# A recommender tower: two low parts made by accumulating DMAs, one more pair split, both ends reordered

## The edit

Items 1 and 3 of layer 2 (`G` before) become kind `A`, and item 2 (`WHOLE` before) becomes `G`. For an `A` item ScalarE also writes the negated rounding into a buffer `added`, and a DMA of GpSimd adds the product to it. TensorE takes these two lows just before the tail of that layer, in the middle of the next chunk. The rings of buffers are counted by a new class, since the numbers of items no longer divide evenly. At the start, the store and the rotations of chunk 0 no longer wait for the low weights, the pairs are copied in order 0 to 9 instead of 7, 8, 9, 0 to 6, and ScalarE issues the store and rotations of chunk 1. In the last chunk the sum of layer 2 is kept three items earlier. In the first block of the small network the passes of the dense inputs come after all others.

```diff
+LAST_KEEP_PLACE = 2
...
-KINDS2 = [V, G, WHOLE, G, V, WHOLE, G, G, V, G]
+KINDS2 = [V, A, G, A, V, WHOLE, G, G, V, G]
...
+HI_RING = Ring(SPLIT, HIS)
+LO_RING = Ring((V, G), LOS)
...
+        added = sb("added", [P, len(ADDED), 2, CHUNK], F32R)
...
         def wait_lo(eng, c, k):
-            kind = items_of(c)[k][2]
+            _, j, kind = items_of(c)[k]
+            if kind == A:
+                eng.wait_ge(s_added[j], 16 * (c + 1))
+                return
...
             def replicate(n, parity):
-                for j in list(range(HEAD2, I1)) + list(range(HEAD2)):
+                start = isinstance(n, int) and n == 0
+                for j in range(I1) if start else list(range(HEAD2, I1)) + list(range(HEAD2)):
...
+                    if isinstance(n, int) and n == 1 and j >= HEAD2:
+                        sp.wait_ge(s_prod, upto(c, at(c, 1, j)))
...
-            sp.wait_ge(s_wlo, 1)
             store_rows(sp, 0, 0)
             rotations(sp, 0, 0)
+            sp.wait_ge(s_wlo, 1)
+            sp.wait_ge(s_rot, 16)
             replicate(0, 0)
-            store_rows(sp, 1, 1)
-            rotations(sp, 1, 1)
+            sp.wait_ge(s_store, 32 * 2)
...
+            def add_product(c, q, k):
+                j = items_of(c)[k][1]
+                pool.wait_ge(s_minus, upto(c, k, (A,)))
+                pool.nop(nofuse=True)
+                pool.dma_start(added[:, ADDED.index(j), :, :].rearrange("p a n -> p (a n)").bitcast(F32),
+                               product_of(q, c, k).rearrange("p a n -> p (a n)"), accum_op=ALU.add) \
+                    .then_inc(s_added[j], 16)
...
+                keep_place = at(c, 2, 0) + (LAST_KEEP_PLACE if items is LAST_ITEMS else KEEP_PLACE)
...
             def round_hi(c, q, k):
...
+                if kind == A:
+                    wait_past(act, s_added_used, len(ADDED) * c)
+                    nc.scalar.activation(added[:, ADDED.index(j), :, :], product_of(q, c, k), ACT.Copy,
+                                         scale=-1.0).then_inc(s_minus, 1)
...
+            def added_passes(c):
+                for n, j in enumerate(ADDED):
+                    row = split_row(2, j)
+                    pe.wait_ge(s_added[j], 16 * (c + 1))
+                    for i in range(2):
+                        last = nc.tensor.matmul(ps_z2[:, :], w_hi[:, row, i, :], added[:, n, i, :], start=False,
+                                                stop=False)
+                    last.then_inc(s_added_used, 1)
...
+                    if (layer, j) == (2, HEAD2):
+                        added_passes(c - 1 if k < at(c, 2, 0) else c)
...
-            pe.wait_ge(s_dense_lo, 2)
...
+                if start:
+                    pe.wait_ge(s_dense_lo, 2)
+                    for m in range(M1):
+                        dense(m, cols)
```

More of the change, by code:

```diff
@@ L85 @@
 F32R = mybir.dt.float32r
-WHOLE, V, G = "whole", "V", "G"
+WHOLE, V, G, A = "whole", "V", "G", "A"
+SPLIT = (V, G, A)
 KINDS1 = [V, G, WHOLE, G, V, G, WHOLE, G, V, WHOLE]
-KINDS2 = [V, G, WHOLE, G, V, WHOLE, G, G, V, G]
+KINDS2 = [V, A, G, A, V, WHOLE, G, G, V, G]
 MID = "TT0T000"
@@ L109 @@
 NI = len(ITEMS)
-NS = count(ITEMS, (V, G))
-STORED = (WHOLE, G)
+NS = count(ITEMS, SPLIT)
+STORED = (WHOLE, G, A)
 NP = count(ITEMS, STORED)
@@ L114 @@
 SPLIT1, SPLIT2 = ([j for _, j, kind in layer if kind != WHOLE] for layer in (LAYER1, LAYER2))
-ALL = (WHOLE, V, G)
+ALL = (WHOLE, V, G, A)
+ADDED = [j for _, j, kind in LAYER2 if kind == A]
+assert all(j < HEAD2 for j in ADDED) and A not in KINDS1
 assert KINDS1[STACKED] != WHOLE and KINDS2[STACKED] != WHOLE
-assert Q % 2 == 0 and NP * Q % PRODS == 0 and NS * Q % HIS == 0 and NS * Q % LOS == 0 and len(TAIL) == 3
+assert Q % 2 == 0 and len(TAIL) == 3
 assert 2 * H1 <= len(SPLIT1) * 2 * S and M1 * H2 <= len(SPLIT2) * 2 * S
@@ L169, in back, with __init__, turn, slot @@
         c, k = c - 1, len(items_of(c - 1))
+class Ring:
+    def __init__(self, kinds, buffers):
+        self.kinds, self.turns = kinds, count(ITEMS, kinds) * Q
+        rounds = -(-self.turns // buffers)
+        short = rounds * buffers - self.turns
+        self.slots = [i for n in range(rounds)
+                      for i in range(buffers - ((n + 1) * short // rounds - n * short // rounds))]
+        assert len(self.slots) == self.turns and short <= rounds
+    def turn(self, q, c, k):
+        own = count(items_of(c)[:k], self.kinds)
+        if isinstance(c, int) and c < 0:
+            return own
+        return (before(c if isinstance(c, int) and c == 0 else Q + q, self.kinds) + own) % self.turns
+    def slot(self, q, c, k):
+        return self.slots[self.turn(q, c, k)]
+    def user_before(self, q, c, k):
+        turn, n = self.turn(q, c, k), 1
+        while self.slots[(turn - n) % self.turns] != self.slots[turn]:
+            n += 1
+        return back(c, k, n, self.kinds)
+PROD_RING = Ring(STORED, PRODS)
+HI_RING = Ring(SPLIT, HIS)
+LO_RING = Ring((V, G), LOS)
 def rows_of(j):
@@ L280, in dlrm_tower @@
         s_log = sem("s_log")
+        s_minus = sem("s_minus")
+        s_added = {j: sem(f"s_added{j}") for j in ADDED}
+        s_added_used = sem("s_added_used")
         s_used = sem("s_used")
@@ L312, in wait_lo, with wait_split_free @@
         def wait_lo(eng, c, k):
-            kind = items_of(c)[k][2]
+            _, j, kind = items_of(c)[k]
+            if kind == A:
+                eng.wait_ge(s_added[j], 16 * (c + 1))
+                return
             eng.wait_ge(s_lov if kind == V else s_log, upto(c, k, (kind,)))
-        def wait_split_free(eng, c, k, buffers):
-            past = back(c, k, buffers, (V, G))
+        def wait_split_free(eng, c, q, k, ring):
+            past = ring.user_before(q, c, k)
             if past:
                 eng.wait_ge(s_used, upto(*past))
[L323 to L332, removed]
         def product_of(q, c, k):
@@ L337, in product_of @@
                 return ps_v[:, :, :]
-            return prod[:, slot_of(q, c, k, STORED, PRODS), :, :]
+            return prod[:, PROD_RING.slot(q, c, k), :, :]
         def make_lo(eng, op, c, q, k, done):
-            eng.wait_ge(s_hi, upto(c, k, (V, G)))
-            wait_split_free(eng, c, k, LOS)
-            low, high = lo[:, split_slot(q, c, k, LOS), :, :], hi[:, split_slot(q, c, k, HIS), :, :]
+            eng.wait_ge(s_hi, upto(c, k, SPLIT))
+            wait_split_free(eng, c, q, k, LO_RING)
+            low, high = lo[:, LO_RING.slot(q, c, k), :, :], hi[:, HI_RING.slot(q, c, k), :, :]
             product = product_of(q, c, k)
@@ L389, in replicate @@
                 c = n - 1
-                for j in list(range(HEAD2, I1)) + list(range(HEAD2)):
+                start = isinstance(n, int) and n == 0
+                for j in range(I1) if start else list(range(HEAD2, I1)) + list(range(HEAD2)):
                     if (not isinstance(n, int) or n > 0) and (2, j) in [x[:2] for x in items_of(c)]:
                         sp.wait_ge(s_prod, upto(c, at(c, 2, j)))
+                        sp.nop(nofuse=True)
+                    if isinstance(n, int) and n == 1 and j >= HEAD2:
+                        sp.wait_ge(s_prod, upto(c, at(c, 1, j)))
                         sp.nop(nofuse=True)
@@ L526, in step @@
                 mine = [k for k, (_, _, kind) in enumerate(items) if kind == G]
-                start, summed = 3, SUM_PLACE
+                start, summed = GATHER_PLACE, SUM_PLACE
                 fields = list(QUARTERS[i]) if tile is not None else []
-                for n, k in enumerate(mine):
+                for k, (_, _, kind) in enumerate(items):
+                    if kind == A:
+                        add_product(c, q, k)
+                    if kind != G:
+                        continue
+                    n = mine.index(k)
                     if n == summed and (not isinstance(c, int) or c > 0):
@@ L567, in _, with wait_prod_free @@
         def _(dve):
-            def wait_prod_free(c, k):
+            def wait_prod_free(c, q, k):
                 if items_of(c)[k][2] == V:
@@ L574, in wait_prod_free @@
                     return
-                past = back(c, k, PRODS, STORED)
+                past = PROD_RING.user_before(q, c, k)
                 if past is None:
@@ L605, in product @@
                 out = product_of(q, c, k)
-                wait_prod_free(c, k)
+                wait_prod_free(c, q, k)
                 if layer == 0:
@@ L636, in step @@
                 items = items_of(c)
+                keep_place = at(c, 2, 0) + (LAST_KEEP_PLACE if items is LAST_ITEMS else KEEP_PLACE)
                 for k, (layer, j, kind) in enumerate(items):
-                    if k == at(c, 2, 0) + KEEP_PLACE and items is not FIRST_ITEMS:
+                    if k == keep_place and items is not FIRST_ITEMS:
                         keep(*((t, q - 1) if q else (t - 1, Q - 1)), upto(c, at(c, 2, I1 - 1)))
@@ L744, in round_hi @@
                 act.wait_ge(s_prod, upto(c, k))
```

(45 more changed lines are left out.)

## What the kernel has to compute

```python
x0 = xk = e                                        # (2048, 39, 16)
for W, b in layers:                                # three, 128 maps each
    z = relu(einsum('bhd,bkd,hks->bsd', x0, xk, W) + b)
    xk, direct = z[:, :64], z[:, 64:]              # last layer: all of z is direct
h = concat([sum_d(concat(directs)), dense_ctx])    # (2048, 272)
y = relu(relu(h @ W1 + b1) @ W2 + b2) @ W3
```

## Where the time went without the edit

| what | before |
|---|---|
| time, median of 3 | 2443.02 us (2440.56 to 2444.78) |
| the profiled execution: time, span | 2445.76 us, 2444.0 us |
| TensorE (PE) busy, share of the span | 2348.0 us, 96% |
| VectorE (DVE) busy | 2256.9 us, 92% |
| GpSimd (POOL) busy | 2081.5 us, 85% |
| ScalarE (ACT) busy | 1376.4 us, 56% |
| DMA moved | 466.71 MB, mean 191 GB/s |
| mean granted TensorE clock, share of full speed | 0.997 |
| chain that ended last | PE 81%, POOL 6%, issue 5%, DVE 4% |

### One profiled run, no edit

One profiled execution on the slowest core, in us unless ns is written; L12 is line 12 of the kernel. 1 busy time (PEld: TensorE's weight loads), 2 busy tenths in 40 slices (PEclk: granted clock), 3 DMA queues, 4 the chain that ended last, 5 costly groups with the idle time before them and its releaser, 6 DMA issues.

```text
span 2444.0 us, 35439 instructions
## 1 busy us (share of the span) xinstructions
PE 2348.0 (96%) x8280; PEld 1538.0 (63%) x8280; DVE 2256.9 (92%) x2137; ACT 1376.4 (56%) x1520; POOL 2081.5 (85%) x1364
## 2 busy tenths in 40 slices
PE   0699999999999999999999999999999999999989
PEld 0366666666666666666666666666666666666656
DVE  0599999999999999999999999999999999999982
ACT  1355555656555565655556565555656555565555
POOL 7599889899999998998999899989989999976660
PEclk9899999999999999999999999999999999999999
DMA  2767767767766776776676667767767766776640
GB/s 67 207 199 208 193 188 209 206 197 208 206 200 190 211 202 195 207 204 200 190 210 203 189 212 209 190 192 212 203 194 210 208 200 188 209 202 194 203 123 0
DMA packets 166936, 466.71 MB, mean 191 GB/s; under 512 B 53483, under 2 KB 67947, under 8 KB 159258
## 3 DMA queue, kind: packets, MB, share of 16 engines
q1 hardware_dynamic: 133850, 349.03, 52.1%
q10 hardware_dynamic: 13020, 111.62, 11.8%
q0 software_dynamic: 19968, 5.15, 2.6%
HBM read 455.78 MB, written 9.84 MB: 191 GB/s over the span
## 4 chain that ended last, share of the span: by engine, by line
PE 81%; POOL 6%; issue 5%; DVE 4%; SPq 2%; DMA 2%; ACT 1%; DVEq 0%; ACTq 0%; POOLq 0%
PE ps_z L852 32%; PE ps_z L894 29%; PE ps_z L868 17%; POOL emb L486 3%; POOL lo L347 2%; SPq L405 2%; DMA x0rep<-x0rows 2%; DVE prod L618 1%; PE ps_x L844 1%; DVE prod L598 1%; DVE ps_v L618 1%; ACT hi L746 1%; DVE lo L347 0%; PE ps_z L984 0%; PE ps_z L949 0%
## 5 line engine op out<-in xcount | busy, mean ns | idle before, releaser
L347 POOL TENSOR_TENSOR lo<-prod,hi 128x1024 fp32r<-128x1024 f32 x576 | 1375.5, 2399 | 145.9 <-ACT hi L746 104.2
L618 DVE TENSOR_TENSOR prod<-x0rep,maps 128x1024 f32<-128x1024 f32 x896 | 1063.0, 1214 | 20.4 <-DMA x0rep<-x0rows 16.1
L852 PE MATMUL ps_z<-prod,w_sb 128*128 128x512 f32 (+1 forms) x2176 | 1010.1, 594 | 12.5 <-DVE prod L598 12.5
L746 ACT ACTIVATE hi<-prod 128x1024 fp32r<-128x1024 f32 x576 | 610.2, 1059 | 468.8 <-DVE prod L618 452.1
L894 PE MATMUL ps_z<-hi,w_lo 128*128 128x512 f32 x1792 | 763.8, 426 | 14.2 <-ACT hi L746 7.8
L486 POOL DMA_INDIRECT emb<-tbl,ids_sb x624 | 597.0, 957 | 143.8 <-issue 123.7
L894 PE MATMUL ps_z<-hi,w_hi 128*128 128x512 f32 x1792 | 709.4, 396 | 0.0
L868 PE MATMUL ps_z<-lo,w_hi 128*128 128x512 f32 x1792 | 691.9, 467 | 8.2 <-DVE lo L347 4.4
L852 PEld LDWEIGHTS ps_z<-prod,w_sb 128*128 128x128 f32 (+1 forms) x2176 | 412.2, 190 | 362.8 <-issue 307.2
L746 ACT ACTIVATE hi<-ps_v 128x1024 fp32r<-128x1024 f32 x384 | 392.8, 1023 | 243.1 <-DVE ps_v L618 230.2
L618 DVE TENSOR_TENSOR ps_v<-x0rep,maps 128x1024 f32<-128x1024 f32 x384 | 470.4, 1225 | 39.1 <-DVE hi L350 12.2
(11 more groups left out here) (70 smaller groups left out, 604.5 us busy)
## 6 DMA issues: line engine op xcount, KB each, us to landing
x0rep<-x0rows SPq DMA_DIRECT2D x640, 256.0 KB, 3.2
x0rep<-x0rows SPq DMA_DIRECT2D x1280, 128.0 KB, 3.3
x0rot<-x0rows ACTq DMA_DIRECT2D x62, 1638.0 KB
emb<-tbl,ids_sb POOLq DMA_INDIRECT x624, 4.0
x0rows<-x0stack ACTq DMA_DIRECT2D x62, 78.0 KB
x0rows<-x0stack ACTq DMA_DIRECT2D x62, 42.0 KB
x0rep<-w_split SPq DMA_DIRECT2D x1, 1920.0 KB, 7.8
logits<-logit SPq DMA_DIRECT2D x15, 128.0 KB
```

Of the source, the lines that this page charges most:

```text
L347: op(low, product, high.bitcast(F32), ALU.subtract).then_inc(done, 1)
L618: nc.vector.tensor_tensor(out, pair(parity, j), twice(maps), ALU.mult) \
L746: nc.scalar.activation(hi[:, split_slot(q, c, k, HIS), :, :], product_of(q, c, k), ACT.Copy).then_inc(s_hi, 1)
L852: last = nc.tensor.matmul(z[:, :], w[0:rows, tile, :], x[0:rows, i, :], start=first and i == 0, stop=final and i == len(tiles) - 1)
```

## Measured

The kernel now needs 10.6% more time.

The changed kernel takes 2704.22 us (median of 4, 2700.84 to 2704.96), against 2443.32 us before: ratio 1.1059, 95% interval 1.1042 to 1.1076. It is 261 us slower. The profiled execution has a span of 2703.1 us.

A forecast was written before the change was run, and what follows sets the result against it. The prediction took TensorE, busy 99.9% in the body, as the bound, with VectorE close at 97.8%. Body 12, start 7, end 3 and 5 sum to 27 us: 2443 - 27 = 2416 us, range 2399 to 2437 us.

The forecast's parts named there:

- TensorE sets the chunk: Body, 64 chunks of 35.7 us: TensorE busy 99.9% at full clock; one split pair saves 0.33 us a chunk, 21 us.
- 60% of the gain: Body: of 21 us less TensorE work only about 60%, 12 us, counted, as VectorE would be 98.7% busy.
- VectorE's work is unchanged: Body: VectorE keeps the same work and would be 98.7% busy at 35.4 us a chunk.
- GpSimd loses a subtraction and gains two issues: Body: in each chunk GpSimd makes one subtraction less and issues two more DMAs; no time was counted for it.
- ScalarE has room: Body: ScalarE was said to have room; no size was given.
- About a fifth more DMA work: Body: accumulating DMAs move 0.5 MB each and read their target too, while the next chunk's pairs are copied.
- The way to the slower side: Body: delayed pairs stall VectorE 0.6 us a chunk beyond the gain; 23 us lost, 2466 us; slower 0.09.
- Start, 7 us: Before chunk 0: first product's 12.58 us wait ends some 10 us earlier, chunk 0 at the copies' pace; 7 us gained.
- End, 8 us: Last chunk and small network: earlier kept sum gives about 3 us, dense passes moved behind the others 5 us.

## Review

### Why the prediction was wrong

Main cause: the change puts new work into the head of each chunk, where VectorE, ScalarE, GpSimd and the pair copies hand over to each other, and where VectorE had 0.8 us of idle time in 35.6 us. With the old kinds of items and only the two ends changed, the kernel takes 2437.28 us, so the whole loss comes from this new work. A chunk became 39.7 us long, VectorE's idle time 4.7 us; 4.1 us in 64 chunks are the 261 us. Three parts stand side by side, and undoing one lets the next set the pace:

- The lane sums (GpSimd's sums over the lanes of the direct outputs, for which ScalarE waits) slid behind the second accumulating DMA in GpSimd's order, since their place is counted in subtractions and the list of kinds changed. ScalarE stood for them 28.4 us in 400 where it had stood 1.2.
- The accumulating DMAs load the DMA engines while the pairs for the next chunk are copied. With the lane sums put back alone, VectorE waited 22.9 us in 400 for copied pairs, and with the DMAs cut to an eighth as well, not at all.
- The negated copies stand in ScalarE's order before the rounding of item 4, for which VectorE then waits 1.5 us.

Put back alone, the lane sums' place gave 34 us and the DMAs at an eighth of their size 44 us; the negated copies at an eighth gave nothing. Lane sums and DMAs together gave 201 us (2503.44 us), and the copies after them another 50 us (2453.11 us). The kernels with small DMAs or copies leave most of the two lows out of the sums, so they show the cause and are no repair. How the three act on each other is not fully shown: with the lane sums put back and the negated copies cut, but the DMAs at full size, the kernel took 2809.60 us, and the pair of small DMAs and small copies was not run. The drop of TensorE's granted clock to 0.98 is no cause: chunks at full clock were as long (40.0 us) as those with a drop (39.1 us).

The steps of the prediction:

- TensorE sets the chunk and has no idle time to give; splitting one more pair takes 0.33 us of its work. The work is right: the kernel after makes it in fewer float32 matmuls (1,920 records against 2,176). The step from work to time failed: 60% of the gain was counted on, and none of it shows. With all three costs undone the chunk was 35.8 us, above the 35.6 us of before. No run tried the split by itself.
- "VectorE's work is unchanged", GpSimd loses a subtraction and gains two issues, "ScalarE has room". The amounts of work are as said (VectorE 2257 us busy before and 2270 us after, GpSimd 2082 and 2069 us, ScalarE 1376 and 1546 us, 57% of the longer span), but the step from there to "room" is the one that failed. An engine with 44% idle time has no room at the place where the next engine waits for it. The order on GpSimd was not followed at all: that the counted place of the lane sums moves could be read from the diff's list of kinds.
- About a fifth more DMA work, just while the pairs are copied. The size was right. Gathers alone put q0 at 2.6% of 2444 us, and now it is 15.1% of 2703 us: 345 us more in 128 DMAs, 2.7 us of all 16 engines for each, if the gathers cost what they did. Plain copies of 0.52 MB take 1.9 us by the page before (52.1% of 2444 us for 349 MB). So 5.4 us were added to 25 us a chunk, 22%; all queues together grew by less, from 0.70 of 35.6 us to 0.73 of 39.7 us, 16%. The Trainium skill says in "Collectives: The Full Stack", under "Stop ④ — SDMA + CCE: where bytes move and the add happens", that an add inside the DMA engine is a read, a read and a write, "with the add free in between". The trace agrees that no compute engine does it. The DMA takes 1.4 times as long as a plain copy of the same size (2.7 us against 1.9); how much of that is the second read and how much the add, no run here separates.
- The way to the slower side was that VectorE stalls for delayed copies, 0.6 us a chunk beyond the gain, 2466 us. The direction and one of the mechanisms were right; the stall was mis-sized sevenfold, since the chunk grew by 4.1 us, and the slower side got a chance of 9%. The two others, the moved sums and the copies on ScalarE, were not named.
- Start, 7 us: nothing came. The row of 12.58 us was taken for the wait of the first product, but it is that of the sixth. With only the ends changed, the first product starts at 76.10 instead of 81.07 us, but the first product of layer 2 at 111.54 instead of 111.23 us: the copies' pace eats the lead (VectorE waits 6.4 us for a copied pair until 99.94 us), which the prediction feared but counted too low.
- End, 8 us: right in size. With only the ends changed the small network starts at 2372.23 instead of 2382.71 us, 10 us earlier, and the kernel is 10 us faster (2437.28 against 2447.31 us). Some 3 us of this lead were there before the end began (a kept sum of VectorE near it starts at 2325.18 instead of 2328.11 us), so the end gave 7 to 8 us.

The end in the kernel with only the ends changed, by its chain of waits:

```profile
2369.02 2.43 POOL lo L380
...
2371.49 0.73 PE ps_z L926 x2
2372.23 3.43 PE ps_v L1036 x8
```

No wait for ScalarE and VectorE stands between the last low and the network's first matmuls any more; before, 5.8 us did (2376.95 to 2382.71 us).

### What to carry to other kernels

Idle time of an engine is no room: before work is added to an engine in a fixed order, ask who waits for its next instruction, and how much slack that one has. A place that is counted in items of one kind moves when the list of kinds changes, so write down the order of each engine before and after. When undoing one suspect gives little, undo two together before acquitting it: 34 and 44 us alone were 201 us together.

### What was not expected of the hardware

- Taking work away made the kernel slower. With the lane sums earlier, cutting the negated copies from 1.04 us to an eighth of the columns raised the time from 2670.57 to 2809.60 us, by way of copied pairs that land late. The mechanism stays open.
- Issuing a copy is not a fixed cost. Between 1000 and 1400 us the issues of pair copies took 0.50 us in the median and 0.88 us at most before, 0.53 and 2.14 us after. With the accumulating DMAs at an eighth the longest was 0.89 us, and 1.03 us with the lane sums put back as well.
- A float32 add by DMA in SBUF took 8.2 us from issue to landing for 512 KB in the median, in the midst of the copies, so its result cannot be used soon. The Trainium skill's page "DMA: Bandwidth & Descriptors" ties accumulation to DMAs issued by GpSimd ("SWDGE vs HWDGE vs iDMA"); no run here tried another engine. In this kernel each such issue took about 1.0 us of GpSimd, less than the 2.4 us of the subtraction that it replaced. What it cost besides was its place: GpSimd stood 48.6 us in all before these issues for ScalarE's negated copies, and whatever is behind the issue in GpSimd's order stands with it.
